# GpSimd's products with B held until VectorE's passes over two SBUF operands are done

### What does this kernel compute?

```
dt  = softplus(dtx @ dt_w.T + dt_b)
dA  = exp(dt[..., None] * A)                        # A: 384 channels x 16 states
dBu = dt[..., None] * Bm[:, :, None, :] * u[..., None]
h_t = dA_t * h_{t-1} + dBu_t                        # the scan, in both directions
y_t = einsum('bdn,bn->bd', h_t, C_t)
h   = h + layernorm(mamba(layernorm(h)))            # a mean, a variance, then (h - mu) * rsqrt(var + eps)
```

### What was edited?

POOL_C, the units whose first product with C is GpSimd's, is another set of eight. In units 2, 7, 9 and 21 GpSimd's product with B moves behind the other work of the unit's slot and waits for a named step of VectorE: the clamp (end of the passes L399 to L407), txt3 (end of L436 to L448), and dt (end of L627 to L633) in both others. The small factor -mean * rstd of the two layer norms moves from GpSimd (three instructions of one column) to VectorE (one of three columns), its second use from slot 15 to slot 16. GpSimd's "bias" (L377) moves from slot 20 to slot 21.

```diff
-POOL_C = (0, 4, 13, 15, 16, 17, 19, 23)
+POOL_C = (0, 4, 8, 13, 14, 16, 18, 21)
+HELD = (2, 7, 9, 21)
...
+        def held(c, w):
+
+            return w in HELD and (w == 9 or not at_end(c))
+
+        def behind_passes(gp, c, w):
+            if w == 2:
+                gp.wait_ge(fv.sem, fv.after("clamp", c + 1))
+            elif w == 7:
+                gp.wait_ge(fv.sem, fv.after("txt3", c + 1))
+            elif w == 9:
+                gp.wait_ge(dv.sem, dv.after("dt", 2 * c + 1))
+            else:
+                gp.wait_ge(dv.sem, dv.after("dt", 2 * c + 2))
...
             first_scanned(gp, c, w - AHEAD)
+            if held(c, w - AHEAD):
+                behind_passes(gp, c, w - AHEAD)
             gp.tensor_tensor(ring[:, w % NRING], dtu[:, d, o, :].unsqueeze(1).to_broadcast([128, GN, T]), brep[:, ng], ALU.mult).then_inc(dbu_ok, 1)
...
-        def pool_shift(gp, c, name):
-
-            gp.wait_ge(qa.sem, qa.after(name, c))
-            alone(gp)
-            for t in range(NT):
-                o = gp.tensor_scalar(qsh[:, t:t + 1], qmv[:, t, 0:1], qrs[:, 1, t:t + 1], -1.0, ALU.mult, ALU.mult)
-            o.then_inc(qp.sem, 1)
+        def dve_shift(v, c, name):
+
+            v.wait_ge(qa.sem, qa.after(name, c))
+            alone(v)
+            v.scalar_tensor_tensor(qsh[:], qmv[:, :, 0], -1.0, qrs[:, 1, :], ALU.mult, ALU.mult).then_inc(qp.sem, 1)
...
-        FETCH = {10: ["load"], 14: ["pstat"], 18: ["angle"], 20: ["bias"], 23: ["turn"]}
+        FETCH = {10: ["load"], 14: ["pstat"], 18: ["angle"], 21: ["bias"], 23: ["turn"]}
...
-                14: ["stat3"], 15: ["rs3", "shift3"], 17: ["x3"], 18: ["x3T0"], 19: ["x3T0_out"], 20: ["x3T1"], 21: ["x3T1_out"],
+                14: ["stat3"], 15: ["rs3"], 16: ["shift3"], 17: ["x3"], 18: ["x3T0"], 19: ["x3T0_out"], 20: ["x3T1"], 21: ["x3T1_out"],
...
             for w in range(U2):
                 if w in POOL_C:
                     yield "product", c, w
-                if w + AHEAD < U2:
+                if held(c, w):
+                    pass
+                elif w + AHEAD < U2:
                     yield "ahead", c, w + AHEAD
...
                 yield from taken[w]
                 yield from slots[w]
+                if held(c, w):
+                    yield "ahead", c, w + AHEAD
```

More of the change, by code:

```diff
@@ L1300, in _ @@
                 "bias": lambda e, c, k: pool_bias(e, c),
-                "shift": lambda e, c, k: None if at_end(c) else pool_shift(e, c, "rs"),
                 "h2": lambda e, c, k: None if at_end(c) else gain_h2(e, c),
-                "shift3": lambda e, c, k: None if at_end(c) else pool_shift(e, c, "rs3"),
             })
@@ L1358, in _ @@
                 "h2": lambda e, c, k: dve_last_h2(e) if at_end(c) else None,
+                "shift": lambda e, c, k: None if at_end(c) else dve_shift(e, c, "rs"),
                 "stat3": lambda e, c, k: dve_stat3(e, c),
+                "shift3": lambda e, c, k: None if at_end(c) else dve_shift(e, c, "rs3"),
                 "x3": lambda e, c, k: norm_x3(e, c) if at_end(c) else None,
```

### What does the profiler show before the change?

The page is one execution under the profiler, slowest core; times in us unless marked ns, Lnnn a source line. Parts: engine busy times, 40 slices in busy tenths (PEclk is TensorE's granted clock), DMA queues, the critical chain, the costliest instruction groups (busy, mean ns, idle before and its releaser), DMA issues. The chain is left out here.

```text
span 1703.2 us, 23612 instructions
## 1 busy us (share of the span) xinstructions
PE 1439.4 (85%) x6746; PEld 962.5 (57%) x6747; DVE 1298.6 (76%) x1475; ACT 871.4 (51%) x1961; POOL 1117.3 (66%) x656
## 2 busy tenths in 40 slices
PE   6786897989789798969888897998662999999997
PEld 4443454545345454534544454454342989999996
DVE  4499999999999999999999999999976222222222
ACT  2565756666675666668566666766630111111111
POOL 2386976888697788869777886986941333343343
PEclk9988998999899999979999898999895999999999
DMA  3414123140412224040313313132104767677672
GB/s 96 168 34 144 57 98 124 56 159 30 156 67 94 91 93 159 11 173 30 130 66 119 127 43 130 55 130 105 61 9 163 267 186 218 203 221 209 208 222 57
DMA packets 67219, 202.90 MB, mean 119 GB/s; under 512 B 17839, under 2 KB 29853, under 8 KB 67133
## 3 DMA queue, kind: packets, MB, share of 16 engines
q1 hardware_dynamic: 54410, 184.89, 30.7%
q0 software_dynamic: 12144, 16.13, 4.9%
q10 hardware_dynamic: 578, 0.99, 0.2%
HBM read 189.95 MB, written 12.03 MB: 119 GB/s over the span
## 5 line engine op out<-in xcount | busy, mean ns | idle before, releaser
L705 POOL TENSOR_TENSOR ring<-dtu,brep 128x1536 f32<-128x1536 f32 x191 | 657.4, 3448 | 173.2 <-DVE states L727 116.2
L747 PE MATMUL py<-ring,ident 128*128 128x384 f32 x1536 | 589.6, 533 | 129.2 <-ACT yg L760 77.7
L727 DVE TENSOR_TENSOR_SCAN states<-states,ring 128x768 f32<-128x768 f32 x320 | 560.5, 1752 | 5.8 <-POOL ring L705 3.7
L747 PEld LDWEIGHTS py<-ring,ident 128*128 128x128 f32 x1536 | 308.4, 207 | 381.9 <-issue 108.0
L690 ACT ACTIVATE states<-dt_,aneg 128x376 f32<-128x376 f32 x768 | 406.5, 561 | 0.0
L729 DVE TENSOR_TENSOR ring<-states,crep 128x768 f32<-128x768 f32 x320 | 306.4, 957 | 11.0
L687 ACT ACTIVATE states<-zero_cols 128x16 f32<-128x16 f32 x384 | 70.2, 183 | 349.3 <-DVE ring L729 325.7
L1563 ACT ACTIVATE act_g<-gate 128x768 f32<-128x768 f32 x55 | 44.6, 810 | 306.6 <-PE up L1557 306.6
L1520 POOL DMA_INDIRECT xs<-x_scratch,yidx x56 | 55.5, 990 | 220.2 <-DVE yweight L1592 182.7
L1586 DVE COPY yidx<-place 128x1 int32 (+1 forms) x56 | 8.5, 154 | 249.1 <-DMA out_tokens<-ys,yidx 249.1
L507 PE MATMUL pf<-xT,wxz 97*128 97x384 f32 (+1 forms) x384 | 147.9, 524 | 29.8 <-ACT zs L522 28.8
(11 more groups left out here) (247 smaller groups left out, 1879.7 us busy)
## 6 DMA issues: line engine op xcount, KB each, us to landing
brep<-b_c_rows SPq DMA_DIRECT2D x64, 768.0 KB, 4.0
crep<-b_c_rows SPq DMA_DIRECT2D x64, 768.0 KB, 5.9
w<-in_w SPq DMA_DIRECT2D x55, 768.0 KB, 4.2
rest<-in_w_rest SPq DMA_DIRECT2D x55, 384.0 KB, 4.7
wd<-in_wd SPq DMA_DIRECT2D x8, 576.0 KB, 6.9
ptok<-in_p_tok SPq DMA_DIRECT2D x8, 384.0 KB, 6.9
pT<-in_p_T SPq DMA_DIRECT2D x7, 384.0 KB, 7.6
out_tokens<-h SPq DMA_DIRECT2D x8, 288.0 KB, 2.2
```

What stands on the lines that cost most here:

```text
L705: gp.tensor_tensor(ring[:, w % NRING], dtu[:, d, o, :].unsqueeze(1).to_broadcast([128, GN, T]), brep[:, ng], ALU.mult).then_inc(dbu_ok, 1)
L727: v.tensor_tensor_scan(h_in, h_in, x_in, 0.0, ALU.mult, ALU.add).then_inc(scan_ok, 1)
L747: mm = pe.matmul(py[:, 0:T], ident[:], ring[:, w % NRING, i, :], start=(ng == 0 and i == 0), stop=False)
```

### How long did it take before?

| | |
|---|---|
| median of 3 runs | 1700.97 us (1696.61 to 1701.62) |
| the profiled execution's own time | 1704.93 us |
| its span | 1703.2 us |
| VectorE busy, 150 to 300 us | 144.87 of 150 us |
| TensorE busy, 150 to 300 us | 126.30 of 150 us |
| GpSimd busy, 150 to 300 us | 118.68 of 150 us |
| ScalarE busy, 150 to 300 us | 98.94 of 150 us |
| VectorE busy, 1300 to 1703 us (experts) | 107.06 of 403 us |
| L725 idle before it, whole span | 18.6 us, 9.5 of it behind ScalarE's decays |

### What did the forecast say?

VectorE was taken to bound the chunks, busy about 145 of 150 us. Some 5.3 us gained less 4.2 given back leaves about 1.1 us a chunk, some 8 us over 7 to 8 chunks: 1701 - 8 = 1693 us, range 1676 to 1708.

### Did it help?

Change in run time: +1.9%.

| | before | after |
|---|---|---|
| median of 4 executions each | 1701.3 us (1696.61 to 1705.38) | 1733.98 us (1732.56 to 1735.63) |
| span of the profiled execution | 1703.2 us | 1731.5 us |
| idle before the first scans into the ring (L725, now L742), whole span | 18.6 us | 27.8 us |

The ratio after to before is 1.0189, with a 95% interval of 1.0173 to 1.0205: the change costs 33 us.

The account below looks back on a forecast made before the run.

Parts of the forecast that it names:

- The mechanism: In the chunks, a VectorE pass with two SBUF operands meeting GpSimd's product with B ends only after it: 4.46 against 1.36 us.
- The gain in busy time: Per chunk on VectorE: L627 returns 2.6 us, of which the moved bias may keep 0.7; L399 1.4, L436 about 0.6.
- The collision in unit 9: The held product starts when dt is done and meets VectorE's three L475 passes: about 2.4 us more a chunk.
- The second shift: On VectorE behind unit 16 it meets GpSimd's product with B: up to 2.7 us wait, counted as 1.5 a chunk.
- the shifts themselves: The two shift factors, moved to VectorE, add 0.3 us a chunk of their own.
- Spreading POOL_C spares perhaps 1 us of waits for ScalarE's decays and 0.4 for GpSimd's inputs: In the chunks, the new units for GpSimd's products with C were to shorten these VectorE waits by those amounts a chunk.
- Both collisions come in full: Strongest opposite case: with bias and new products with C keeping 2 us at unit 21, about 1 us lost a chunk, 1709 us.

### Why was the prediction wrong?

The prediction was 1693 us, 8 us faster, with a range of 1676 to 1708 us; the kernel takes 1734 us, 33 us slower. The main cause of the measured loss is two collisions that the change itself makes between VectorE and GpSimd: the three normalizing passes of the next chunk's input beside the held product of unit 9, and the small shift factor of the second layer norm beside the product that follows unit 16. With unit 9's product held past those passes and the shift factors back on GpSimd, and all the rest of the change kept, the kernel took 1684.6 us, 49 us less. Both were named in advance; they were counted too low, and a gain was booked elsewhere that turned out to be a loss. Point by point:

- **The mechanism held.** A pass of VectorE over two SBUF operands that meets GpSimd's product with B ends only after it. The passes around which the product was held became short: the first over the step sizes fell from 2.68 to 1.42 us, the first of the range reduction from 2.38 to 0.95, the first of the embedding to 0.42. The Trainium skill, page "SBUF — State Buffer", section "Who interferes with whom", says that a VectorE instruction with two SBUF inputs contends with a GpSimd instruction that reads SBUF, that the port pair which the two share is an exclusive lock, and that the order of issue decides who blocks. The trace agrees in both directions: GpSimd's two bias instructions took 3.08 us beside such passes and 1.96 us before.
- **The gain in busy time was put at 3.9 us a chunk (5.3 less the 1.4 of waits below) and came out at 4.4.** From 90 to 1265 us the stretched passes gave back 35.5 us (17.7 in the step sizes, 8.8 and 3.1 in the range reduction, 5.9 in the embedding), and the bias, moved in front of the passes of unit 21, took 4.8 of it.
- **The collision in unit 9 was put at 2.4 us a chunk and measured 3.1** (11.4 to 33.2 us over 7 chunks). The held product was released by dt, but the next thing on VectorE is not a scan: it is the three normalizing passes of the next chunk's input, which took 4.74 us in place of 1.63. Waiting for these too brought 33 us alone, 1733.98 to 1700.57 us. The Trainium skill, in the same section of "SBUF — State Buffer", lists `tensor_scalar` among the instructions that can take the shared pair, in a mode for a single input. These passes are of that kind, and the trace agrees: 4.74 us beside GpSimd's product, 1.13 us with GpSimd at rest.
- **The second shift was counted at 1.5 us a chunk, and the shifts themselves at 0.3; together they measured 2.9** (20.2 us over 7 chunks). The pass over three columns behind unit 16 met GpSimd's product with B in all seven chunks and took 2.83 to 2.95 us in six of them and 1.68 in the last; the one behind unit 7 took 0.15 each time. Moving both shifts back to GpSimd brought 18 us alone. The prediction had 2.7 us as the most and counted about half, but in a fixed order of work the two met every time.
- **The step that failed most is "Spreading POOL_C spares perhaps 1 us of waits for ScalarE's decays and 0.4 for GpSimd's inputs".** VectorE's idle time in the chunks did not shrink by 1.4 us a chunk, about 10 in all; it rose by 17.6 us. Waits for the decays rose from 11.1 to 15.4 us (with both collisions taken out they were 11.4, no less than before), and those for GpSimd's inputs fell by 1.3 us in all. The new places alone, without holds, made the kernel 10 us slower (1712.74 against 1702.63 us), with waits for decays of 17.7 us and with the passes over the step sizes stretched 7.0 us further. With the holds in place the old and the new places came out alike (1685.12 and 1684.6 us), so the new places never brought the gain that was counted.
- **A cost was missing.** The last transfer of B waits for unit 23's product, and the transfers of C stand behind it in the queue. Holding that product made one transfer of B and four of C go out within 7.1 us, just ahead of the loop's head; before, the four of C took 13.3 us. At the loop's head VectorE then idled 4.7 to 5.1 us in each of three turns, against 2.4 to 2.5. Sending the first C ahead of the last B took this back to 2.7 to 2.8 us and the kernel from 1684.6 to 1674.9 us. The late C itself was not what VectorE waited for: it had landed at 684.1 us, VectorE went idle at 685.0 and the scan began at 689.76. In all 24 turns of the loop that the traces of eight kernels hold, the scan began 1.6 to 1.9 us after a packet of the instruction queue had ended, which fits a late arrival of the loop's instructions; this was not tested by a run of its own, and the cause stays open there.
- **A sum was off.** "Both collisions come in full", with 2 us kept at unit 21, was priced at 1709 us. By its own terms it takes 1.2 and 1.3 us more from a gain of 1.1, which is a loss of 1.4 us a chunk and some 1711 us. It had the right direction, but it too left the idle time out.

The forecast's error of 41 us is thus, in trace time, some 27 us of idle time, 13 us of the two collisions, and 3 us the other way in the gains; the other 4 us lie between the profiled spans, which differ by 28.3 us, and the medians, which differ by 32.7. Of the idle time the 6 us of waits for TensorE's results (3.4 to 9.4) came with the holds: they were 3.8 with the new places alone and 10.4 with the holds alone. In the kernel without the collisions, sending the first C ahead took them from 9.0 to 5.3 us. Which link makes them late was not tried.

The change is a loss because its hold in unit 9 ends one step too early and because its second shift meets GpSimd. Its holds alone, the one of unit 9 extended by a single step, are worth 16 us (1685.12 against 1701.43 us).

### What carries over to other kernels?

When one engine is held back so that another can pass, look at what the second engine runs next after the release and at everything that waits for the held instruction, queued transfers behind it included; the release belongs behind the last exposed pass. Before moving even a pass of three columns to the other engine, find what GpSimd is doing at that moment: the pass costs what is left of that instruction on top of its own time. Idle time of a saturated engine is a term of the sum to be derived from the order of work, not a small bonus to be guessed. And where an edit shortens a wait as forecast, look in the trace whether what was thought to be awaited had not landed long before.

### What did the runs show of the hardware?

- The size of a VectorE pass does not protect it: 128x3 elements took 0.15 us with GpSimd at rest and 2.95 us when it began 0.5 us into a GpSimd instruction of 3.44 us.
- Passes with one tensor input (TENSOR_SCALAR, 128x192, float32) are held as well: three took 1.13 us with GpSimd at rest, 1.63 beside a GpSimd instruction of 1.06 us, and 4.74 beside one of 3.50 us, although the first of them had started ahead of it.
- Five transfers of 768 KB started within 7.1 us gave a landing in 5.5 to 8.3 us for those of C, and the DMA share stayed near 1.0 for some 8 us.
- At the loop's head VectorE idles though all that its next instruction needs is there (before at 677.10 us, after at 685.02): 2.4 to 2.5 us a turn in the kernel before, 4.7 to 5.1 us in the changed kernel, whose turns end in that burst. Its next instruction began 1.6 to 1.9 us after a packet of the instruction queue had ended, in 24 turns of 24.
